# Ranked row stores on SyncE, and a last layer on ranked tiles with one-hot products

## The diff under test

The second layer's finished rows stay in ranked order: SyncE stores them plainly, six tiles late, and the moments and the first column stay in SBUF. One-hot matrices of the node numbers are built at the start of that layer. The last layer works on ranked tiles: products with the one-hots carry its column to node order for the adjacency product and its result back to ranked order, and GpSimd scatters the output rows, one tile at a time. The ring has 38 slots for 40. Around the first layer GpSimd clears the spared tiles while the table is reloaded, VectorE clears the whole ring, SyncE stores the ranks, and the end of the first layer is reordered. The core of the diff, without the dense path and the moved buffers:

```diff
-RING2 = 40
+RING2 = 38
...
             pool.wait_ge(s["ranked"], 2)
-            side = rows1.rearrange("(t p two) w -> p t two w", p=P, two=2)[:, :, 0:1, 2 * D:ROW]
-            pool.dma_start(side.rearrange("p t a o -> p t (a o)"), listf[:, :, :]).then_inc(s["tab_in"], 16)
...
             pool.dma_start(tabw[:, 0:T, :], table.rearrange("(t p) n -> p t n", p=P)).then_inc(s["tab_in"], 16)
-            pool.wait_ge(s["tab_in"], 32)
 
         def clear(pool):
             pool.wait_ge(s["agg_done"], T)
-            pool.memset(adj8[:, T - SPARED:T, :, :].rearrange("p t c i -> p (t c i)").bitcast(F32), 0.0)
-            pool.memset(carve(CLEAR, CLEAR), 0.0).then_inc(s["cleared"], 1)
+            pool.memset(adj8[:, T - SPARED:T, :, :].rearrange("p t c i -> p (t c i)").bitcast(F32), 0.0).then_inc(s["cleared"], 1)
+            pool.wait_ge(s["tab_in"], 16)
+            pool.wait_ge(s["side_out"], 16)
             pool.wait_ge(s["cleared"], 2)
...
+            def side_ranks():
+                sp.wait_ge(s["ranked"], 2)
+                side = rows1.rearrange("(t p two) w -> p t two w", p=P, two=2)[:, :, 0:1, 2 * D:ROW]
+                sp.dma_start(side.rearrange("p t a o -> p t (a o)"), listf[:, :, :]).then_inc(s["side_out"], 16)
...
-            dve.memset(carve(0, CLEAR), 0.0).then_inc(s["cleared"], 1)
+            dve.memset(carve(0, 2 * CLEAR), 0.0).then_inc(s["cleared"], 1)
...
+        ids = tabw[:, 0:T, 2 * SLOTS:2 * SLOTS + 1].rearrange("p t o -> p (t o)")
+        hot = comb[:, :].bitcast(FP8).rearrange("p (t n) -> p t n", n=P)
+        hotT = carve(13376, T * P // 4).bitcast(FP8).rearrange("p (t n) -> p t n", n=P)
+        column = listf[:, :, :].rearrange("p t k -> p (t k)").bitcast(BF16).rearrange("p (t n) -> p t n", n=T)
+        mv2, y0 = carve(15720, 2 * T), carve(15720 + 2 * T, T)
+        lo, hi = rank[:, :].bitcast(F32), carve(15720 + 3 * T, T)
+        identc = carve(10752, P // 2).bitcast(BF16)
+        HOT_GROUP, HOT_STEPS = 4, 7
+
+        def one_hots(dve):
+
+            st = Steps(dve, s["hot_step"], 0, paced)
+            node_lo, node_hi = absent[:, :].bitcast(I32), degree[:, :].bitcast(I32)
+            st(dve.tensor_scalar(node_lo, ids, P - 1, None, ALU.bitwise_and))
+            st(dve.tensor_scalar(node_hi, ids, 7, None, ALU.logical_shift_right))
+            st(dve.tensor_copy(identc, ident))
+            st.wait()
+            st(dve.tensor_scalar(lo, node_lo, 2.0 ** WORD, None, ALU.mult))
+            st(dve.tensor_scalar(hi, node_hi, 2.0 ** WORD, None, ALU.mult))
+            st.wait()
+            def equal(out_ap, of, n, **kind):
+                return dve.tensor_tensor(out_ap, of.rearrange("p (t o) -> p t o", o=1).to_broadcast([P, T, n]),
+                                         cf[:, C_GROUP:C_GROUP + n].rearrange("p (o n) -> p o n", o=1).to_broadcast([P, T, n]),
+                                         ALU.is_equal, **kind)
+
+            st(equal(hot, lo, P, saturate=False))
+            st(equal(column, hi, T))
+            st.wait()
+            assert st.count == HOT_STEPS
+            dve.wait_ge(s["hot_out"], T // HOT_GROUP)
+
+        def turn_hots(pe):
+            pe.wait_ge(s["hot_step"], HOT_STEPS)
+            for g in range(T // HOT_GROUP):
+                if g >= 2:
+                    pe.wait_ge(s["hot_out"], g - 1)
+                for j in range(HOT_GROUP):
+                    mm = pe.matmul(ps[:, 4 + g % 2, j * P:(j + 1) * P], hot[:, g * HOT_GROUP + j, :], identc, start=True, stop=True)
+                mm.then_inc(s["hot_turned"], 1)
+
+        def keep_hots(act):
+            for g in range(T // HOT_GROUP):
+                act.wait_ge(s["hot_turned"], g + 1)
+                act.activation(hotT[:, g * HOT_GROUP:(g + 1) * HOT_GROUP, :], ps[:, 4 + g % 2, :].rearrange("p (t n) -> p t n", n=P),
+                               ACT.Copy, saturate=True).then_inc(s["hot_out"], 1)
+
+        def load_last(sp):
+            sp.dma_start(w3n, dram["WN3T"].rearrange("(k p) n -> p k n", p=P)).then_inc(u3["w_in"], 16)
+            sp.dma_start(w3s, dram["WS3T"].rearrange("(k p) n -> p k n", p=P)).then_inc(u3["w_in"], 16)
+
+        w3s = weights[:, 0:KD * D].rearrange("p (k n) -> p k n", k=KD)
+        w3n = weights[:, KD * D:2 * KD * D].rearrange("p (k n) -> p k n", k=KD)
...
-                    if t >= 4:
+                    if 4 <= t != T - 1:
                         project(t - 4)
                     if t + 1 < T:
                         ask(t + 1)
                     if t < T:
                         total(t)
+                    if t == T - 1:
+                        project(t - 4)
...
-                    if t % 2 and 3 <= t <= T + 1:
-                        root(t - 3)
-                        normalize(t - 3)
-                        normalize(t - 2)
+                    if t % 2 and 3 <= t < T or t == T:
+                        last = t - 2 if t == T else t - 3
+                        root(last)
+                        normalize(last)
+                        normalize(last + 1)
...
+                late = 6
+
+                def store(t):
+                    sp.wait_ge(S["added"], t + 1)
+                    sp.dma_start(rows(yst, t), y2[t % YB]).then_inc(S[Y_OUT[t % YB]], 16)
+
                 for t in range(T):
                     before = PLACE2[t][1]
                     if before is not None:
@@ -1446,21 +1518,22 @@
                     arrived = lane(S, "own_in", t)
                     sp.dma_start(block_of(t)[:, 0, :], x2[t * P:(t + 1) * P, :]).then_inc(arrived, 16)
                     sp.dma_start(qb[t % LANES], q2[t * P:(t + 1) * P, :]).then_inc(arrived, 16)
+                    if t >= late:
+                        store(t - late)
+                    if t == late:
+                        sp.wait_ge(S["w_done"], 1)
+                        load_last(sp)
+                for t in range(T - late, T):
+                    store(t)
+                for k in range(YB):
+                    sp.wait_ge(S[Y_OUT[k]], 16 * len(range(k, T, YB)))
...
-                def scatter(t):
-
-                    pool.wait_ge(S["y_ready"], t + 1)
-                    pool.sem_inc(paced, 1)
-                    pool.indirect_dma_start(out=yst, out_offset=bass.IndirectOffsetOnAxis(ap=tabw[:, t, 2 * SLOTS:2 * SLOTS + 1], axis=0),
-                                            in_=y2[t % YB], in_offset=None).then_inc(S[Y_OUT[t % YB]], 16)
-
...
-                    if t >= late:
-                        scatter(t - late)
...
                 multiply_pair(pe, S, 3)
+                turn_hots(pe)
...
                 keep_pair(act, S, both2)
+                keep_hots(act)
...
+                dve.wait_ge(layer_sems[1]["proj"], T)
+                for k, name in enumerate(X_STORED):
+                    dve.wait_ge(layer_sems[1][name], 16 * len(range(k, T, len(X_STORED))))
+                one_hots(dve)
                 dve.wait_ge(S["w_in"], 48)
...
-                    dve.bn_aggr(y2[t % YB][:, D:D + 2], stat2[:, 0:6]).then_inc(S["y_ready"], 1)
+                    back(dve.bn_aggr(mv2[:, 2 * t:2 * t + 2], stat2[:, 0:6]))
+                    back(dve.tensor_copy(y0[:, t:t + 1], y2[t % YB][:, 0:1]))
...
-                sp.dma_start(w3n, dram["WN3T"].rearrange("(k p) n -> p k n", p=P)).then_inc(u3["w_in"], 16)
-                sp.dma_start(w3s, dram["WS3T"].rearrange("(k p) n -> p k n", p=P)).then_inc(u3["w_in"], 16)
-                with sp.Fori(0, T // 2) as i:
-                    sp.wait_ge(u3["out_ready"], i * 2 + 2)
-                    dst = out[bass.ds(i * (2 * P), 2 * P), :].rearrange("(a p) n -> p a n", p=P)
-                    sp.dma_start(dst, ys[:, bass.ds(i * 2, 2), 0:D]).then_inc(u3["out"], 16)
-                sp.wait_ge(u3["out"], 16 * T // 2)
+
+            @block.gpsimd
+            def _(pool):
+                for t in range(T):
+                    pool.wait_ge(u3["out_ready"], t + 1)
+                    pool.indirect_dma_start(out=out, out_offset=bass.IndirectOffsetOnAxis(ap=tabw[:, t, 2 * SLOTS:2 * SLOTS + 1], axis=0),
+                                            in_=ys[:, t, :], in_offset=None).then_inc(u3["out"], 16)
+                pool.wait_ge(u3["out"], 16 * T)
...
+                for t in range(T):
+                    if t % CHUNK == 0:
+                        pe.wait_ge(u3["parts"], t // CHUNK + 1)
+                    mm = pe.matmul(ps[:, 6, 0:PARTS * T], hot[:, t, :], spread[:, t, :, :].rearrange("p m n -> p (m n)"),
+                                   start=(t == 0), stop=(t == T - 1))
+                mm.then_inc(u3["s_done"], 1)
+                pe.wait_ge(u3["parts"], T // CHUNK + 2)
...
+                pe.wait_ge(u3["parts"], T // CHUNK + 3)
+                for b in range(2):
+                    for j in range(HALF):
+                        for m in range(PARTS):
+                            mm = pe.matmul(ps[:, b, j * T:(j + 1) * T], hotT[:, b * HALF + j, :], sb3[:, m, :],
```

(124 more changed lines are left out.)

15 lines of the change are left out of this document (4 added, 11 removed).

## What the kernel has to compute

```python
# second sparse layer: softmax attention over the neighbours
scores = jnp.where(adj == 0, -jnp.inf, jnp.einsum('nd,md->nm', X @ Wq.T, X @ Wk.T) * scale)
out = jax.nn.softmax(scores, axis=-1) @ (X @ Wv.T) @ Wo.T + bo
...
# last layer: one column of the features, summed over the neighbours
s = adj_f @ node_feats[:, 0]
neigh_term = s[:, None] * jnp.sum(w_neigh, axis=1)[None, :]
return jax.nn.relu(node_feats @ w_self.T + neigh_term)
...
x = _layernorm(x + _L2_gnn_ref(...), axis=-1)
x = _layernorm(x + _L3_gnn_ref(...), axis=-1)
```

## The kernel as it stood

| quantity | value |
|---|---|
| median time | 1046.01 us |
| profiled execution, its time | 1049.03 us |
| its span in the trace | 1047.2 us |
| busy: TensorE, VectorE, GpSimd, ScalarE | 801.8, 692.3, 435.6, 338.7 us |
| gathers, both sparse layers (L1136) | 318, 1.00 to 1.05 us each on average |
| scatters of the second layer (L1455) | 32, 1028 ns each |
| granted TensorE clock, 800 to 850 us | 0.87 |

### One profiled run, no edit

The page is one execution under the profiler, slowest core; times in us unless marked ns, Lnnn a source line. Parts: engine busy times, 40 slices in busy tenths (PEclk is TensorE's granted clock), DMA queues, the critical chain, the costliest instruction groups (busy, mean ns, idle before and its releaser), DMA issues. The chain is left out here.

```text
span 1047.2 us, 14762 instructions
## 1 busy us (share of the span) xinstructions
PE 801.8 (77%) x4416; PEld 530.0 (51%) x4416; DVE 692.3 (66%) x2178; ACT 338.7 (32%) x938; POOL 435.6 (42%) x436
## 2 busy tenths in 40 slices
PE   6979999999999997227787889845666677643884
PEld 5735555555555453116665667624444445432763
DVE  4687778888888833367888899804654556741475
ACT  0513333234332343000112223324443444421375
POOL 1400000000000066777777777257777777730000
PEclk9989999999999998559899999967888988986987
DMA  8666787867873132556888989543479644415012
GB/s 282 68 71 114 120 136 119 135 129 126 128 128 87 62 114 90 152 168 197 243 267 270 279 296 299 171 144 115 120 140 178 162 133 151 137 50 183 1 66 95
DMA packets 77950, 155.15 MB, mean 148 GB/s; under 512 B 13041, under 2 KB 41715, under 8 KB 77872
## 3 DMA queue, kind: packets, MB, share of 16 engines
q0 software_dynamic: 31200, 95.35, 43.8%
q1 hardware_dynamic: 46672, 58.87, 16.3%
HBM read 184.28 MB, written 34.77 MB: 209 GB/s over the span
## 5 line engine op out<-in xcount | busy, mean ns | idle before, releaser
L495 PE MATMUL ps<-s_region,s_adj 128*128 128x512 f16 x1024 | 244.2, 382 | 0.0
L1136 POOL DMA_INDIRECT s_region<-x,s_region x143 | 150.2, 1050 | 69.4 <-issue 42.4
L495 PEld LDWEIGHTS ps<-s_region,s_adj 128*128 128x128 fp8e4 x1024 | 98.4, 98 | 115.3 <-issue 20.4
L1490 PE MATMUL ps<-s_region,s_cf 128*128 128x256 f32 x350 | 104.0, 457 | 63.5 <-ACT s_region L1522 63.5
L1136 POOL DMA_INDIRECT s_region<-rows,s_region x133 | 133.6, 1004 | 43.4 <-issue 40.3
L1548 DVE CUSTOM_DVE_ANT_0 ps<-s_region 128x256 f32<-128x256 f32 x175 | 69.0, 457 | 104.3 <-DMA s_region<-x,s_region 103.9
L293 POOL DMA_DIRECT2D s_adj<-in_adj_tiles x32 | 17.4, 543 | 263.2 <-PE ps L422 233.5
L1490 PEld LDWEIGHTS ps<-s_region,s_cf 128*128 128x128 f32 x350 | 75.9, 228 | 90.3 <-ACT s_region L1522 62.7
L1522 ACT ACTIVATE s_region<-s_region 128x256 f32<-128x256 f32 x175 | 73.3, 496 | 1.0
L1226 PE MATMUL ps<-s_region,s_cf 128*128 128x256 f32 x266 | 68.6, 412 | 0.0
L1334 DVE TENSOR_TENSOR s_region<-s_region,ps 128x1280 f32<-128x1280 f32 (+8 forms) x24 | 39.1, 1631 | 39.0 <-DMA s_region<-rows,s_region 36.8
(11 more groups left out here) (243 smaller groups left out, 1588.3 us busy)
## 6 DMA issues: line engine op xcount, KB each, us to landing
s_adj<-in_adj_tiles POOLq DMA_DIRECT2D x38, 512.0 KB, 8.7
rows<-s_region SPq DMA_DIRECT2D x32, 264.0 KB, 2.5
s_region<-in_xx SPq DMA_DIRECT2D x32, 256.0 KB, 5.5
rows<-s_region SPq DMA_DIRECT2D x32, 256.0 KB, 3.2
s_region<-yst SPq DMA_DIRECT2D x4, 1032.0 KB, 9.2
s_adj<-in_xT SPq DMA_DIRECT2D x4, 1024.0 KB, 9.2
x<-s_comb SPq DMA_DIRECT2D x32, 128.0 KB, 4.2
q<-s_weights SPq DMA_DIRECT2D x32, 128.0 KB, 4.5
```

What stands on the lines that cost most here:

```text
L495: mm = pe.matmul(BANK_A[a % 2], adj8[:, a, c, :], xp[:, c, :], start=(c == 0), stop=(c == T - 1))
L1136: pool.indirect_dma_start(out=out_ap, out_offset=None, in_=src, in_offset=bass.IndirectOffsetOnAxis(ap=idx, axis=0), bounds_check=last, oo ...
L1490: mm = pe.matmul(bank, ident, block[:, k, :], start=(k == 0), stop=(k == CAPS[t]))
```

## Expected

GpSimd's gathers and scatters were taken to pace the second sparse layer. Terms of -28 - 7 - 3 - 2 + 2 + 6 = -32 us gave 1014 us, between 1003 and 1027.

## Timing with the edit

Change in run time: -3.4%.

The changed kernel takes 1010.88 us (median of four runs, 1005.82 to 1014.81) where the kernel before took 1046.12 us beside it: a ratio of 0.9658, 95% interval 0.9627 to 0.9689, faster. The forecast was 1014 us.

The account below looks back on a forecast made before the run.

Parts of the forecast that it names:

- Its sign: Whole kernel: faster, at a chance of 0.92; within 0.3% 0.03, slower 0.05.
- Two large terms: Second sparse layer: 28 us gained in the layer; early plain store of its rows: 2 us gained.
- Main cause: Second sparse layer: GpSimd paces it, each scatter of a finished tile taking 1.33 us; SyncE storing instead speeds it up.
- Gain in the layer: Second sparse layer: tile 25 ready 27 us sooner without 20 scatters; the layer's gain put at 28 us.
- Gain at the layer's end: End of the second sparse layer: the early plain store gains 2 us, an estimate.
- Before the first layer: Ahead of the first layer: one clear under the table wait, another on VectorE; 7 us gained of 9 us moved.
- the reordered end of the first layer: End of the first sparse layer: reordering it gains some 3 us, an estimate.
- The last layer, two terms: Last layer: 2 us lost to extra products and reductions despite earlier statistics; 6 us lost to the final scatters.
- the last eight scatters: End of the last layer: eight scatters at 1.33 us need 10.6 us, against scaling in 4.04 us; 6 us lost.
- The rival: VectorE, TensorE and ScalarE already pace most tiles: scatters give only 5 us, added work costs 22; about 1051 us; slower 0.05.

## Afterwards

### Why the prediction was right in its sum, and where its terms were off

The forecast was 1014 us and the kernel takes 1010.88. Its sign, its main cause and the size of the sum hold. Two large terms were off in opposite directions, one by 4 to 7 us and one by 7 us, and the sum hid it: that it came within 3 us is in part luck.

**Main cause, right.** The forecast said that GpSimd paces the second sparse layer, so that taking its scatters of finished rows away (1.33 us each) speeds it up. It does, and this is the gain. With the stores alone put back on GpSimd, all the rest of the change kept, the kernel took 1046.34 us, the time of before (1.0007 of it). With plain stores by SyncE but GpSimd held at the same places by clearing a dead buffer, moving nothing, it took 1041.21 us. Both times the layer, from its first gather to its last add 222 us in the changed kernel, grew by about seven tenths of the time that GpSimd was held (25.0 of 36 us, 28.1 of 42). It is the engine's time, not the transfer.

**Gain in the layer, too large.** The forecast took 28 us. The layer shrank from 242.7 us to 222.1, by 20.6 us, and to 218.5 to 220.3 in three more traces of variants with the same second layer, so by 20.6 to 24.2. The failed step is the pace of the last tiles. The forecast counted 27 us from the scatters ahead of tile 25 and read the chain of VectorE, TensorE and ScalarE as binding only behind it, at 3.26 us a tile, from tiles with two neighbours. Once the scatters were gone, tiles with three were held by that chain too: tiles 24 to 28 took 3.53 to 3.56 us each, and from about tile 20 on most scores no longer waited for a gather. The last gather of tile 25 comes 23.3 us sooner in the layer, its first score only 19.3; for tile 31 it is 28.7 and 20.6. The sum also had no term for building the one-hots at the layer's start. There one comparison of 4.42 us held a gather for 5.03 us instead of 1.00, which set the gathers back by 4.0 us at first, and the first score came 5.2 us later, as VectorE waits for the turned one-hots. What this costs at the layer's end is not shown: with the comparison cut into 16 pieces the layer took 220.6 us, while three traces without that cut have it in 218.5 to 220.3.

**Gain at the layer's end, too small.** The forecast called it 2 us for the plain store. From the last add to the last layer's first instruction it was 12.22 us, and is 2.84: 9.4 us. The missed step is that GpSimd was the last engine to finish the layer. With one wait added, so that GpSimd finishes with SyncE's stores, the same way took 8.01 us and the time rose to 1017.47. So some 5 us of the 9.4 are paid for GpSimd finishing last. For the rest, GpSimd's last scatter began 2.2 us after the last add and then had to be issued and to land; no run separates these.

**Before the first layer, right in mechanism.** Forecast 7 us for what GpSimd is spared ahead of its first gather, by clearing under the wait for the table and handing half a clear to VectorE. With this part undone (ranks stored by GpSimd, its clears behind the reload) the first gather came 7.5 us later and the next layer 8.2 us later, the time 1016.22 us. The two traces differ by 10.1 us there; the other 2.6 us stand ahead of the table's first scatter, were there with the part undone, and are not told apart from the spread of traces (365.3 to 370.4 us at that scatter). For the reordered end of the first layer the forecast was 3 us; that layer takes 0.8 to 2.7 us less in eight traces of the changed kernel and its variants than in the one trace before, and no run undid this part alone.

**The last layer, two terms.** Forecast: 2 us lost from the block's start to the last scaling, for the extra products and reductions; measured 1.7 us won (1.7 to 4.3 over the eight traces). The statistics start 14 us sooner in the block and the adjacency product 9.3 us sooner. The product then takes 1.9 us longer in this trace, with 5.1 us of it at the lower clock for 1.0 before (14.0 to 16.5 us over the eight traces, for 14.57), and the way back to ranked order costs 5.3 us (from the product's end to the first use of its result 9.3 us instead of 4.0, of which the 96 small products are 2.74). Forecast for the last eight scatters: 6 us; measured 8.5, and with the output stored plainly by SyncE the stretch from the last scaling's start to the end was back at 6.8 us from 15.3. The sum had counted the issues alone: the span ends 4.5 us behind the last scatter on GpSimd, where before it ended 2.8 us behind the last scaling.

**The rival.** That other engines already pace most tiles, so that dropping the scatters gives only 5 us, falls: the layer shrank by at least 20.6 us, and grew again by 25.0 with the stores put back. It holds for the last tiles, and there it cost part of the 28 us that the forecast counted.

### What to carry to other kernels

A queue that paces a stage should carry only what no other engine can issue: 27 scatters of 1.33 us among 143 gathers cost 25 us, and the plain stores by SyncE no wait that shows: its loads land in a median of 2.4 us and the gathers in 3.1 (2.2 and 3.0 before). Do the sum per tile with each engine's chain, as the gain ends where the next chain binds, and look at who finishes a block last. When such a move needs a reordering elsewhere, count that too: putting the rows back at the end costs 8.5 us here.

### What the runs showed of the hardware

- VectorE and GpSimd hold each other up, for whole instructions, and by kind. A comparison with both inputs in SBUF (4.42 us) held an indirect gather for 5.03 us, beside the same work cut into 16 pieces gathers took 1.03 to 1.04 us. The Trainium skill, "SBUF — State Buffer", "Who interferes with whom", says that a VectorE instruction with two SBUF inputs contends with a GpSimd instruction that reads SBUF: by that rule a gather, which reads its row numbers there, waits, and the trace agrees (5.03 for 1.00 us). The same section infers that such a VectorE instruction does not hold up the writing of DMA descriptors; the gather was held all the same, and the measurement decides.
- The other way round, a scalar operation of VectorE on 128x480 took 5.50 us beside GpSimd's 5.22 us clear before the change and 0.47 us after it, while two clears side by side (6.88 on VectorE, 5.23 on GpSimd) cost each other nothing.
- Twenty-seven scatters of 128 elements of 4 bytes lengthened the second layer by 48 us (270.24 for 222.07), where 27 scatters of whole rows of 1024 bytes between its gathers cost 25: GpSimd issues either in 1.02 to 1.04 us, but beside the small ones SyncE's loads land in a median of 6.8 us instead of 2.4 and the gathers in 9.0 instead of 3.1. The Trainium skill, "DMA: Bandwidth & Descriptors", "Specifications", puts the least transfer for full rate at 512 bytes, with a read-modify-write below; the trace agrees in direction, and no run here shows the threshold.
- A block's end comes some 5 us later where GpSimd finishes it last, with one wait more and no work more (8.01 against 2.84 us from the last add to the next block's first instruction).
